# Twenty-four steps of unread TensorE products in the gaps of stage two

## The edit

TensorE gets a new step, busy, of three products of the identity with itself into the fourth quarter of the bank ps_hT, which nothing reads and where hT never writes. It waits for nothing and signals nothing. Twenty-four of these steps stand in TensorE's list, three and two in the first fp4 layer, eighteen from the transposes of zT:0 to before z2T:0, and one behind z2T:2. The lists of all four engines are reordered around them: on TensorE, qkv:1.3 goes behind wo:0, fc:0.0-3 ahead of attT:1, and q_xT, hT and down steps trade places; on the others neighbouring steps change places, with no step added or taken away.

```diff
+BUSY = 3
...
 STAGE2_PE = """
-    gateup:0.0-3 q_xT:1 gateup:1.0-1 hT:0.0-1 down:0.0 hT:0.2 down:0.1 hT:0.3 down:0.2-3 q_xT:2 gateup:1.2-3
-    hT:1.0-1 down:1.0-1 zT:0 qkv:0.0-2 hT:1.2 qkv:0.3 hT:1.3 down:1.2-3 zT:1 qkv:1.0-1 zT:2 qkv:1.2-3 attT:0 wo:0
-    z2T:0 fc:0.0-1 attT:1 proj:0.0 wo:1 fc:0.2-3 proj:0.1-3 attT:2 z2T:1 wo:2 fc:1.0-3 proj:1.0-2 z2T:2 proj:1.3
-    fc:2.0-2 proj:2.0 fc:2.3 proj:2.1-3 q_xT:3 gateup:2.0-1 q_xT:4 gateup:2.2-3 gateup:3.0-1 q_xT:5 gateup:3.2-3
-    hT:2.0-1 down:2.0 hT:2.2 down:2.1 hT:2.3 down:2.2-3 hT:3.0-1 down:3.0 hT:3.2 down:3.1 hT:3.3 down:3.2-3
+    gateup:0.0-3 busy:0 busy:1 busy:2 q_xT:1 gateup:1.0-1 busy:3 busy:4 hT:0.0-1 down:0.0 hT:0.2 down:0.1 hT:0.3
+    down:0.2-3 q_xT:2 hT:1.0 gateup:1.2-3 hT:1.1 down:1.0-1 zT:0 busy:5 busy:6 qkv:0.0-1 busy:7 busy:8 qkv:0.2-3
+    busy:9 zT:1 hT:1.2 down:1.2 hT:1.3 qkv:1.0 down:1.3 qkv:1.1 busy:10 busy:11 busy:12 busy:13 zT:2 busy:14 qkv:1.2
+    busy:15 busy:16 busy:17 attT:0 wo:0 busy:18 qkv:1.3 busy:19 busy:20 busy:21 busy:22 z2T:0 fc:0.0-3 attT:1 wo:1
+    proj:0.0-3 z2T:1 attT:2 fc:1.0 wo:2 proj:1.0 fc:1.1-3 proj:1.1-3 z2T:2 busy:23 fc:2.0-3 proj:2.0-3 q_xT:3
+    gateup:2.0-1 q_xT:4 gateup:2.2-3 gateup:3.0-1 q_xT:5 hT:2.0 gateup:3.2-3 hT:2.1 down:2.0-1 hT:2.2-3 down:2.2-3
+    hT:3.0 down:3.0 hT:3.1-2 down:3.1 hT:3.3 down:3.2-3
 """
...
+            def busy(n):
+                for _ in range(BUSY):
+                    pe.matmul(ps_hT[:, CH * P:(CH + 1) * P], ident[:, :], ident[:, :], start=True, stop=True)
+
...
+                if step == "busy":
+                    busy(n)
```

More of the change, by code:

```diff
@@ L162 @@
 STAGE2_POOL = """
-    q_scale:1 q_scale:2 divide_x:1 scale_x:1 divide_h:0.0-3 scale_h:0.0 divide_x:2 scale_h:0.1-3 divide_h:1.0-1
+    q_scale:1 divide_x:1 q_scale:2 scale_x:1 divide_h:0.0-3 scale_h:0.0 divide_x:2 scale_h:0.1-3 divide_h:1.0-1
     scale_x:2 scale_h:1.0-1 l_scale:0.1 l_scale:0.0 divide_h:1.2-3 l_scale:1.1 l_scale:1.0 scale_h:1.2-3
-    features:0.0-3 mult1:0.3 mult1:0.1 l_scale:2.1 mult2:0.3 mult2:0.1 features:1.0-1 den:0 mult1:1.1 divide:0
-    mult2:1.1 features:1.2-3 l_scale:0.2 l_scale:2.0 mult1:1.3 den:1 x_plus:0 divide:1 mult2:1.3 l_scale:1.2 den:2
@@ L167 @@
-    divide:2 x_plus:1 q_scale:3 l_scale:2.2 divide_x:3 x_plus:2 q_scale:4 scale_x:3 divide_x:4 q_scale:5 scale_x:4
-    divide_x:5 divide_h:2.0-1 scale_x:5 divide_h:2.2-3 scale_h:2.0-1 divide_h:3.0 scale_h:2.2 divide_h:3.1
-    scale_h:2.3 divide_h:3.2 scale_h:3.0 divide_h:3.3 scale_h:3.1-3
+    features:0.0-2 mult1:0.1 features:0.3 mult1:0.3 mult2:0.1 l_scale:2.1 features:1.0-1 mult2:0.3 mult1:1.1 den:0
+    features:1.2 divide:0 mult2:1.1 x_plus:0 l_scale:0.2 l_scale:2.0 features:1.3 mult1:1.3 den:1 divide:1 mult2:1.3
@@ L170 @@
+    l_scale:1.2 den:2 divide:2 x_plus:1 q_scale:3 l_scale:2.2 divide_x:3 x_plus:2 q_scale:4 scale_x:3 divide_x:4
+    q_scale:5 scale_x:4 divide_x:5 divide_h:2.0-1 scale_x:5 divide_h:2.2 scale_h:2.0 divide_h:2.3 scale_h:2.1
+    divide_h:3.0 scale_h:2.2 divide_h:3.1 scale_h:2.3 scale_h:3.0 divide_h:3.2-3 scale_h:3.1-3
 """
 STAGE2_ACT = """
-    silu:0.0-1 size_x:1 silu:0.2-3 magic:0.0 q_xT:1 magic:0.1-3 silu:1.0-1 hT:0.0 size_x:2 hT:0.1 magic:1.0 hT:0.2-3
-    magic:1.1 q_xT:2 silu:1.2-3 hT:1.0-1 z:0 zT:0 magic:1.2-3 project:0.0-1 hT:1.2 project:0.2 hT:1.3 project:0.3
@@ L174 @@
[L174 to L177, removed]
+    silu:0.0 size_x:1 silu:0.1-3 magic:0.0 q_xT:1 magic:0.1-3 silu:1.0-1 size_x:2 hT:0.0-2 magic:1.0 hT:0.3
+    magic:1.1 q_xT:2 hT:1.0 silu:1.2-3 hT:1.1 z:0 zT:0 magic:1.2-3 project:0.0-2 z:1 project:0.3 hT:1.2 zT:1
@@ L178 @@
+    project:1.0 hT:1.3 project:1.1 z:2 zT:2 project:1.2 attT:0 project:1.3 z2:0 z2T:0 gelu:0.0-2 attT:1 gelu:0.3
+    z2:1 z2T:1 attT:2 gelu:1.0-3 z2:2 z2T:2 size_x:3 gelu:2.0-3 q_xT:3 size_x:4 silu:2.0-1 q_xT:4 size_x:5
+    silu:2.2-3 magic:2.0-1 silu:3.0-1 magic:2.2 q_xT:5 magic:2.3 hT:2.0 silu:3.2-3 hT:2.1 magic:3.0-1 hT:2.2-3
+    magic:3.2 hT:3.0 magic:3.3 hT:3.1-3
 """
 STAGE2_DVE = """
-    q_stats:1 q_apply:1 q_stats:2 scales_x:1 h:0.0-1 h_max:0.0-1 h_over:0.0 round_x:1 h_inv:0.0 h_over:0.1 h:0.2
@@ L181 @@
[L181 to L190, removed]
@@ L191 @@
-    h_inv:2.3 h_round:2.1 h:3.0-1 h_max:3.0-1 h_over:3.0 h_shift:2.2 h_inv:3.0 h_over:3.1 h_shift:2.3 h_round:2.2
-    h_inv:3.1 h:3.2-3 h_round:2.3 h_max:3.2-3 h_over:3.2-3 h_inv:3.2 h_shift:3.0 h_round:3.0 h_shift:3.1 h_inv:3.3
-    h_shift:3.2 h_round:3.1-2 q_x:3 h_shift:3.3 h_round:3.3 q_x:4 q_x:5
+    q_stats:1 q_apply:1 scales_x:1 q_stats:2 h:0.0 round_x:1 h:0.1 h_max:0.0-1 h_over:0.0 q_apply:2 h:0.2 h_over:0.1
+    h_inv:0.0 h_max:0.2 h:0.3 h_inv:0.1 h_over:0.2 h_max:0.3 h_inv:0.2 h_over:0.3 h_shift:0.0 h_inv:0.3 h_round:0.0
@@ new lines @@
+    h_shift:0.1 scales_x:2 h_shift:0.2-3 h_round:0.1-3 h:1.0-1 h_max:1.0-1 h_over:1.0-1 h_inv:1.0 round_x:2
+    h_inv:1.1 operands:0 h_shift:1.0 h_round:1.0 h_shift:1.1 q_x:0 h_round:1.1 l_stats:0 bias:0 shift:0.1 h:1.2-3
+    h_max:1.2-3 h_over:1.2 l_apply:0 h_inv:1.2 h_over:1.3 q_x:1 h_inv:1.3 l_stats:1 h_shift:1.2 h_round:1.2
+    h_shift:1.3 shift:1.1 h_round:1.3 l_apply:1 mult1:0.0 sum1:0.0 mult2:0.0 mult1:0.2 q_x:2 sum1:0.1 l_stats:2
+    sum1:0.2-3 mult2:0.2 shift:2.1 sum2:0.1 sum2:0.0 sum2:0.2-3 invert:0 sum1:1.1 mult1:1.0 sum1:1.0 x1:0 x1_stats:0
@@ new lines @@
+    sum2:1.1 shift:0.2 mult2:1.0 mult1:1.2 sum2:1.0 sum1:1.2 mult2:1.2 invert:1 sum1:1.3 sum2:1.2 x1:1 x1_stats:1
+    sum2:1.3 shift:1.2 l_apply:2 invert:2 l_x:0 q_stats:3 x1:2 x1_stats:2 q_apply:3 shift:2.2 scales_x:3 l_x:1
+    q_stats:4 round_x:3 q_apply:4 scales_x:4 l_x:2 q_stats:5 round_x:4 q_apply:5 scales_x:5 h:2.0-1 h_max:2.0-1
+    h_over:2.0 round_x:5 h_over:2.1 h_inv:2.0 h:2.2 h_inv:2.1 h_max:2.2 h:2.3 h_over:2.2 h_shift:2.0 h_max:2.3
+    h_inv:2.2 h_shift:2.1 h_over:2.3 h_round:2.0 h_inv:2.3 h:3.0-1 h_round:2.1 h_max:3.0-1 h_over:3.0 h_shift:2.2
@@ L194 @@
+    h_inv:3.0 h_shift:2.3 h_over:3.1 h_round:2.2 h_inv:3.1 h:3.2-3 h_round:2.3 h_shift:3.0 h_round:3.0 h_max:3.2-3
+    h_over:3.2-3 h_inv:3.2 h_shift:3.1 h_inv:3.3 h_round:3.1 q_x:3 h_shift:3.2 h_round:3.2 h_shift:3.3 h_round:3.3
+    q_x:4 q_x:5
 """
 STAGE2_PE = """
-    gateup:0.0-3 q_xT:1 gateup:1.0-1 hT:0.0-1 down:0.0 hT:0.2 down:0.1 hT:0.3 down:0.2-3 q_xT:2 gateup:1.2-3
-    hT:1.0-1 down:1.0-1 zT:0 qkv:0.0-2 hT:1.2 qkv:0.3 hT:1.3 down:1.2-3 zT:1 qkv:1.0-1 zT:2 qkv:1.2-3 attT:0 wo:0
-    z2T:0 fc:0.0-1 attT:1 proj:0.0 wo:1 fc:0.2-3 proj:0.1-3 attT:2 z2T:1 wo:2 fc:1.0-3 proj:1.0-2 z2T:2 proj:1.3
```

## The program it belongs to

```python
x = x + 0.5 * L0_ffn(layernorm(x))         # stage one
x = x + L0_attn(layernorm(x))              # stage one
x = x + 0.5 * L0_ffn(layernorm(x))         # stage one
x = x + 0.5 * fp4_ffn(layernorm(x))        # stage two, units 0 to 2
x = x + L1_attn(layernorm(x))              # stage two
x = x + 0.5 * fp4_ffn(layernorm(x))        # stage two, units 3 to 5

def fp4_ffn(x):     # blocks of 16 values rounded to a grid of 8 sizes, three linear maps
    h = silu(fp4_linear(x, w_gate)) * fp4_linear(x, w_up)      # 128 -> 352
    return fp4_linear(h, w_down)                               # 352 -> 128

def L1_attn(q_x):   # per token: the 16 heads act as a sequence of linear attention
    xn = ln(q_x); q, k, v = xn @ wq + bq, xn @ wk + bk, xn @ wv + bv
    fq, fk = elu(q) + 1, elu(k) + 1
    kv = sum over heads of fk * v
    attn = (fq @ kv) / (fq . sum(fk) + 1e-6)
    x = xn_in + attn @ wo + bo
    return x + gelu(ln(x) @ fc_w + fc_b) @ proj_w + proj_b     # 128 -> 512 -> 128
```

## Baseline

| What | Value |
|---|---|
| time, median of 3 runs | 449.62 us (449.46 to 449.85) |
| the profiled execution: its time, and the span of its slowest core | 450.24 us, 448.5 us |
| TensorE busy (matmul) | 352.1 us, 79% of the span |
| VectorE busy | 385.9 us, 86% |
| ScalarE busy | 316.9 us, 71% |
| GpSimd busy | 166.8 us, 37% |
| mean granted TensorE clock of the eight cores | 0.905 to 0.934 |
| spans of the eight cores | 442.4 to 448.5 us |

### Profiler output for the unedited kernel

The page is one execution under the profiler, slowest core; times in us unless marked ns, Lnnn a source line. Parts: engine busy times, 40 slices in busy tenths (PEclk is TensorE's granted clock), DMA queues, the critical chain, the costliest instruction groups (busy, mean ns, idle before and its releaser), DMA issues. The chain is left out here.

```text
span 448.5 us, 6881 instructions; the slowest of 8 cores (442.4 to 448.5 us)
## 1 busy us (share of the span) xinstructions
PE 352.1 (79%) x2019; PEld 159.9 (36%) x2019; DVE 385.9 (86%) x905; ACT 316.9 (71%) x813; POOL 166.8 (37%) x250
## 2 busy tenths in 40 slices
PE   0868877789899999998878888861777926499876
PEld 0422112222255555454313121220455503256545
DVE  5989999999999879937999999966798896877984
ACT  8359999899929663899999999982345714335543
POOL 5271000112013532462012000103485799755584
PEclk9969999979999999999999999996779575559989
DMA  5464320003500342035003410000200000000001
GB/s 124 141 176 141 112 86 1 1 2 115 169 22 4 105 114 91 26 97 164 26 0 99 147 64 0 2 0 1 71 0 3 1 0 0 0 1 1 0 1 48
DMA packets 18463, 24.20 MB, mean 54 GB/s; under 512 B 4055, under 2 KB 15706, under 8 KB 17562
## 3 DMA queue, kind: packets, MB, share of 16 engines
q1 hardware_dynamic: 18426, 23.76, 17.9%
HBM read 16.74 MB, written 6.82 MB: 53 GB/s over the span
## 5 line engine op out<-in xcount | busy, mean ns | idle before, releaser
L626 ACT ACTIVATE exps<-ring,f_negmax 128x512 f32<-128x512 f32 x256 | 173.3, 822 | 8.7 <-DVE f_negmax L831 7.7
L831 DVE TENSOR_REDUCE f_negmax<-ring 128x1 f32<-128x512 f32 x256 | 157.2, 678 | 7.0 <-PE ring L1031 6.5
L1031 PE MATMUL ring<-qs,ks 125*128 125x512 bf16 x256 | 84.5, 394 | 26.1 <-ACT exps L626 20.6
L626 ACT ACTIVATION_READ_ACCUMULATOR exps<-ring,f_negmax 128x1 f32 x256 | 87.3, 342 | 0.0
L1044 PE MATMUL f_av<-exps,f_vs 128*32 128x512 f32 x512 | 66.7, 616 | 3.5 <-POOL f_vs L549 3.5
L1031 PEld LDWEIGHTS ring<-qs,ks 125*128 125x128 bf16 x256 | 21.7, 97 | 108.5 <-ACT exps L626 88.2
L549 POOL TENSOR_TENSOR f_vs<-f_v,f_inv 128x64 f32<-128x64 f32 x32 | 9.4, 294 | 136.1 <-DVE f_inv L838 130.9
L919 DVE TENSOR_REDUCE a_mx<-ring 128x1 f32<-128x384 f32 (+3 forms) x88 | 50.0, 633 | 2.4 <-PE ring L1062 2.4
L1060 PE MATMUL ring<-ks,qs 125*128 125x128 bf16 (+3 forms) x128 | 28.2, 301 | 0.9 <-DMA ks<-scratch_k 0.3
L1079 PE MATMUL ring<-qs,ks 128*128 128x512 bf16 (+3 forms) x128 | 24.1, 300 | 0.7 <-DVE a_mx L919 0.5
L705 ACT ACTIVATE a_expsA<-ring 128x512 f32<-128x512 f32 x32 | 17.1, 612 | 7.8 <-PE ring L1079 7.7
(11 more groups left out here) (258 smaller groups left out, 706.8 us busy)
## 6 DMA issues: line engine op xcount, KB each, us to landing
qs<-scratch_q SPq DMA_DIRECT2D x36, 96.0 KB
ks<-scratch_k SPq DMA_DIRECT2D x36, 96.0 KB
qs<-scratch_q SPq DMA_DIRECT2D x18, 192.0 KB
ks<-scratch_k SPq DMA_DIRECT2D x18, 192.0 KB
scratch_q<-parts_q SPq DMA_DIRECT2D x12, 256.0 KB, 2.5
scratch_k<-parts_k SPq DMA_DIRECT2D x18, 128.0 KB, 2.5
scratch_q<-parts_q SPq DMA_DIRECT2D x6, 128.0 KB, 2.7
x<-in_L_attn_x SPq DMA_DIRECT2D x2, 256.0 KB, 3.4
```

The lines of the kernel that those rows point to most:

```text
L626: act.activation(pt[q % NBUF][:, j, i * SEQ:(i + 1) * SEQ], bank("f_scores", n, r), ACT.Exp, bias=f_negmax[:, r % 16:r % 16 + 1], accum_ou ...
L831: dve.tensor_reduce(f_negmax[:, r % 16:r % 16 + 1], bank("f_scores", n, r), AX.X, ALU.max, negate=True).then_inc(f_max_done, 1)
L1031: pe.matmul(dst, ks[b][0:MROW, h, kb * P:(kb + 1) * P], qs[b][0:MROW, h, :], start=True, stop=True).then_inc(f_sc_pe, 1)
```

## Timing with the edit

New time over old: 0.9898, so faster.

The kernel after takes 446.13 us (median of 4 runs), beside 449.74 us for the kernel before; the ratio is 0.9898, 95% interval 0.9877 to 0.9919, a gain of 1.0%, or 4.6 us of 449.7. One of the four runs was disturbed and is left out of the ratio, which is why the ratio gives a little more than the medians.

A forecast was written before the change was run, and what follows sets the result against it. It took the last quarter as bound by VectorE's long products and sums and, from attention into the linear layers, by TensorE at a low clock. Of 7.4 us for the clock not all would go; 7 us in all gave 442.6 us (437 to 447.5).

The forecast's parts named there:

- the fillers raise the clock: Last quarter: 24 filler steps, an estimated 16 us at full clock, mostly where TensorE would wait, should keep the clock up.
- the mean clock rises by about 0.035: Three stretches, 361 to 405 us, hold about 31 us at 1.2 GHz; all gone, mean clock rises 0.035, worth 7.4 us.
- the price of the clock: Core 1 against core 7: 0.029 more mean clock, ends 6.1 us earlier, so about 2.1 us per 0.01.
- a little of it from the fillers and orders further up: Before the last-quarter gaps: a small, unsized part of the 7 us gain counted in all.
- The way to a slower time: Fillers too sparse, 8 steps ahead of needed products at 1.28 us each: some 4 us lost, 453.5 us; chance of slower 0.09.

## Looking back

### Why the prediction was right in its direction and range, and which steps failed

The prediction was 442.6 us (437 to 447.5). The kernel takes 446.13 us, a gain of 1.0% (ratio 0.9898), in the range and about two thirds of the 7 us that were forecast. That the time fell in the range is in part luck: the prediction put nearly all of the gain on the clock, and the fillers with their attention order brought 0.4% alone, about 1.6 us; about as much came from orders in the fp4 layers that it put at little.

**The main cause of the gain** is two parts, each worth about a third of a per cent alone: new orders of the two fp4 layers, which need no filler, and fillers that bring TensorE back to 2.4 GHz for the products on the path, under an attention order with which they do not stand in the way. With the fp4 orders alone the ratio to the kernel before was 0.9968, with the fillers and the attention order but the old fp4 orders 0.9964, with all 0.9898; the two parts sum to 0.7% of the 1.0%, and with intervals of 0.2 to 0.3% to either side the rest is not told from chance. Read by stretches, means over eight cores: the first fp4 layer went from 30.1 to 28.1 us and the last from 30.5 to 28.9 us, and both stayed so (28.2 and 29.3 us) with no filler products in the kernel. The two linear layers behind the attention went from 36.9 to 34.7 us, and back to 36.7 us when the thirteen fillers ahead of them were taken out. The attention itself became longer, 33.7 to 35.6 us. The new orders without fillers were slower than the kernel before (ratio 1.0033), and the fillers between the old orders changed nothing (1.0002), so the attention order and the fillers need each other.

**Right: the fillers raise the clock, and the products of the linear layers run at it.** From 388 to 405 us the granted clock of core 7 was 0.58 before and 1.00 after. With the new orders and no fillers it was 0.50 to 0.52 from 345 to 388 us on the slowest core, and the kernel was slower than before (ratio 1.0033); under these orders, then, the fillers are worth 1.35%. The Trainium skill, "TensorE: Matmul & The Clock Gate", section "What's actually happening", puts it that the half rate is the default and activity releases it; the traces agree (0.50 from 361 to 370 us on a core whose TensorE did nothing there, in the new kernel without the thirteen fillers of the attention's waits, and 0.92 on a core of the full change, with four filler steps up to 363 us).

**Right in size, but not from where it was counted: the mean clock rises by about 0.035.** It went from 0.918 to 0.956, by 0.038. The prediction counted the 0.035 on core 7 from three stretches between 361 and 405 us. There these stretches gave about 0.030 (their clocks went from 0.71, 0.50 and 0.58 to 0.92, 0.86 and 1.00), and the core rose by 0.041, from 0.905 to 0.946; the rest came from other stretches, as from 345 to 361 us, where the clock went from 0.68 to 1.00.

**Wrong: the price of the clock.** The prediction took 2.1 us per 0.01 of mean clock from two cores of one profile, one 6.1 us ahead of the other. With the fillers between the old orders the mean clock rose to 0.945 and the time did not change (ratio 1.0002). A mean clock counts the time in which TensorE waits for others, and there a higher clock buys nothing; and the fillers can take back what they give: in that kernel, on one core, nine products ahead of the attention's transposes ran to 379.78 us at 1.2 GHz, 3.5 us after the attention was ready. The difference between the two cores had been real, but half of it, 3.3 us, lay in the two linear layers alone (35.7 us on one core and 39.0 on the other), where TensorE's products are on the path; so it is no price for the clock elsewhere.

**Wrong: "a little of it from the fillers and orders further up".** The two fp4 layers became 2.0 and 1.6 us shorter, about as much as the linear layers with their higher clock (2.1 us), and for the last layer the prediction had no term. In the last layer, before (core 7), gateup:3.2 waits for VectorE, and the clock falls behind that wait (1.00 from 429.0 to 429.5 us, 0.50 from 430 to 433); after (core 0), hT:2.0 and the gateup follow at the full rate:

```profile
429.60 1.51 PE L2076 MATMUL s_gate<-wT,s_x_T 128*128 128x352 f32 x2 [2.38 <-DVE s_h L1891]
```

```profile
426.77 0.52 PE L2090 MATMUL s_hT<-ident,s_hq 128*128 128x128 f32 x3 [1.83 <-POOL s_hq L1670]
427.13 0.76 PE L2080 MATMUL s_gate<-wT,s_x_T 128*128 128x352 f32 x2
```

The clock is not all of it. In the kernel before it fell like this on three cores, on three more only under the last down products (0.75 from 22 us of the layer on), and on cores 1 and 5 not at all. These two took 29.85 us for the last layer, the six others 30.5 to 31.2, and after the change all eight took 28.9 to 29.0. By these rows an estimated 0.9 us of the 1.6 comes from the order at an unchanged clock, and 0.7 from the clock.

In the first layer VectorE is the limit (22.05 of 23 us busy from 322 to 345 us before, on core 2), and two steps of its list there move further than to a neighbour's place. Splitting the biases, here its second operation, ran before the update of x in the kernel before, and behind it in the kernel with the new orders and no fillers; copying the qkv weights moved the other way (core 2 of each):

```profile
334.33 0.90 DVE L1939 TENSOR_TENSOR s_brest<-s_brow,s_bparts 5x128 f32<-5x128 f32 x1
...
338.50 0.68 DVE L1923 SCALAR_TENSOR_TENSOR x<-s_down,x 128x512 f32<-128x512 f32 x1
```

```profile
333.74 1.04 DVE L1935 COPY s_wqkv<-s_wraw 128x128 f32<-128x128 f32 x2
...
336.12 0.68 DVE L1927 SCALAR_TENSOR_TENSOR x<-s_down,x 128x512 f32<-128x512 f32 x1
...
338.86 0.28 DVE L1943 TENSOR_TENSOR s_brest<-s_brow,s_bparts 5x128 f32<-5x128 f32 x1
```

From the first gateup the update starts after 22.8 us in the one (315.71 to 338.50) and 21.7 us in the other (314.40 to 336.12). Ahead of the update there is 1.9 us less of splitting (334.12 to 336.04) and 1.1 us more of copying (333.66 to 334.78), so this exchange does not make up the 2.0 us; 0.56 us of the lead is there before either of them. Which of the moves is worth how much was not tried.

**Missing: the attention grew by 1.9 us.** In the new order VectorE's product mult2:0.0 meets GpSimd's mult1:0.1, on all eight cores. Before (core 7), and after (core 0, with GpSimd's products and the small operation that meets the next one):

```profile
354.50 1.36 DVE L1610 TENSOR_TENSOR s_prod<-s_f,s_kv 128x1152 f32<-128x1152 f32 x1
```

```profile
354.91 2.62 POOL L1606 TENSOR_TENSOR s_prod<-s_f,s_va 128x1152 f32<-128x1152 f32 x1
355.08 3.66 DVE L1614 TENSOR_TENSOR s_prod<-s_f,s_kv 128x1152 f32<-128x1152 f32 x1
...
363.00 2.61 POOL L1614 TENSOR_TENSOR s_prod<-s_f,s_kv 128x1152 f32<-128x1152 f32 x1
363.12 2.52 DVE L1871 TENSOR_SCALAR s_l_vare<-s_l_mv 128x2 f32<-128x2 f32 x1
```

VectorE's product takes 3.66 us instead of 1.36; the 2.30 us more are close to the 2.45 us that GpSimd's product still had to run (355.08 to 357.53). The operation on 128x2 values takes 2.52 us and ends with the other product of GpSimd, but that happened before too, with 2.19 us. The Trainium skill, "SBUF — State Buffer", section "SBUF: two separate sides", says that a VectorE operation with two inputs in SBUF and a GpSimd operation that reads SBUF share a pair of ports as an exclusive lock, and that the one that comes second is fully blocked until the first is through; the two products agree. The collision is not the whole story: with the fp4 orders alone, where the product takes 1.36 us on seven cores and 1.66 on one, the attention also took 34.6 us, 0.8 more than before, so part of what the first layer gained is lost again in the attention. With the new attention order, all fillers and the old fp4 orders it took 35.2 us. How the 1.9 us divide was not tried.

**The way to a slower time** that the prediction named, fillers in front of needed products, shows when the same fillers stand between the old orders: there those ahead of the attention's transposes end 1.4 to 3.5 us after the attention is ready, on all eight cores, and the attention stretch took 35.6 us instead of 33.7. The clock fell again on three cores besides, so that on these the linear layers kept 36.9 to 38.5 us. In the change itself the orders avoid both: the fillers end before the attention does, and the linear layers take 34.4 to 35.3 us on all cores. So the danger was rightly named, and what failed is the thought that the reordering is a side matter.

### What to carry to other kernels

Fillers for the clock pay only where TensorE is on the path behind a wait, and only if they have ended when the awaited operand comes; the same fillers were worth nothing with one order of steps and 1.35% with another. Price a higher clock by the stretches in which TensorE is waited for, not by the mean clock of a core. Where the metric is the slowest of several cores, look at a stretch on all of them first: the fp4 orders alone took 2.3 us off the mean core of their profile and 1.4 us (0.3%) off the time, as the clock still fell on three cores, while the fillers under their attention order took more off the slowest core (1.2 us) than off the mean (0.5 us).

### What was not expected of the hardware

The same program runs the two linear layers in two ways: in the kernel before, the way from the first product of wo:0 to the second fp4 layer took 35.4 to 35.8 us on five cores and 38.9 to 39.0 us on three, with a granted clock of 0.76 to 0.86 from 388 to 405 us on the five and 0.58 to 0.63 on the three. Which cores fall on which side differed from kernel to kernel; with all the fillers and the new orders it was 34.4 to 35.3 us on all eight. Even 3.62 us of fillers without a break, at the full rate, did not always hold the clock: on core 7 of the kernel with the fillers between the old orders they ended at 384.4 us, and behind waits of 1.87 and 0.96 us the clock fell under the next two fc products (3.15 us, a granted clock of 0.60), and four proj products took 2.08 us, as at 1.2 GHz in the kernel before.
